# Attention in a transformer kernel: two of eight heads take their exponential on ScalarE straight from the score banks

### What is the reference?

```python
    NEG = -9000000000000000.0
    B, N, H, HD = 128, 128, 8, 16
    q = split_heads(x @ Wq + bq)
    k = split_heads(x @ Wk + bk)
    v = split_heads(x @ Wv + bv)
    scores = jnp.einsum('bhqd,bhkd->bhqk', q, k) / np.float32(np.sqrt(HD))
    scores = jnp.where(adj[:, None, :, :] > 0, scores, jnp.float32(NEG))
    attn = jax.nn.softmax(scores, axis=-1)
    out = jnp.einsum('bhqk,bhkd->bhqd', attn, v)
```

### Which lines change?

Queries are scaled by -0.25 rather than 0.25, and the mask constant changes its sign, so that the banks hold the negative scores. VectorE takes the minimum in place of the maximum. For heads 0 to 5 it writes minimum minus negative score, which is score minus maximum as before, and ScalarE takes their exponential in place. For heads 6 and 7 ScalarE reads the bank itself, one instruction per head, with scale -1 and the minimum as its bias per row, and writes the result to `probs`. TensorE waits for these reads (`bank_read`) before it writes the fourth bank for the next tile; the other three are guarded by the subtraction, as before.

```diff
+    SR = 3
...
-        dve.tensor_scalar(qb[:], cols[:, 0:1], 0.25, None, ALU.mult).then_inc(prep, 1)
+        dve.tensor_scalar(qb[:], cols[:, 0:1], -0.25, None, ALU.mult).then_inc(prep, 1)
...
-            dve.tensor_scalar(negmask[:, q], adj[:, q], 0.0, NEG, ALU.is_le, ALU.mult).then_inc(s["mask_ready"], 1)
+            dve.tensor_scalar(negmask[:, q], adj[:, q], 0.0, -NEG, ALU.is_le, ALU.mult).then_inc(s["mask_ready"], 1)
...
-            dve.tensor_reduce(smax[:].rearrange("p (r e) -> p r e", e=2), S_heads, AX_X, ALU.max).then_inc(s["max_done"], 1)
+            dve.tensor_reduce(smax[:].rearrange("p (r e) -> p r e", e=2), S_heads, AX_X, ALU.min).then_inc(s["max_done"], 1)
             wait(dve, "max_done", t + 1)
             wait(dve, "pt_ps", 2 * (t - 1))
-            dve.tensor_tensor(probs[:, b].rearrange("p (r e) k -> p r e k", e=2), S_heads,
-                              smax[:].rearrange("p (r e) -> p r e", e=2).unsqueeze(3).to_broadcast([P, 4, 2, P]),
-                              ALU.subtract).then_inc(s["sub_done"], 1)
+            dve.tensor_tensor(probs[:, b, 0:2 * SR].rearrange("p (r e) k -> p r e k", e=2),
+                              smax[:, 0:2 * SR].rearrange("p (r e) -> p r e", e=2).unsqueeze(3).to_broadcast([P, SR, 2, P]),
+                              S_heads[:, 0:SR], ALU.subtract).then_inc(s["sub_done"], 1)
...
-                act.activation(QT[:, q], M0[:, :], ACT.Identity, bias=qb[:], scale=0.25).then_inc(s["q_sb"], 1)
+                act.activation(QT[:, q], M0[:, :], ACT.Identity, bias=qb[:], scale=-0.25).then_inc(s["q_sb"], 1)
...
                 if has(t, 0, NT):
+                    wait(act, "max_done", t + 1)
+                    for h in range(2 * SR, H):
+                        last = act.activation(probs[:, j % 2, h], S_heads[:, h // 2, h % 2], ACT.Exp, bias=smax[:, h:h + 1], scale=-1.0)
+                    last.then_inc(s["bank_read"], 1)
                     wait(act, "sub_done", t + 1)
-                    pr = probs[:, j % 2]
+                    pr = probs[:, j % 2, 0:2 * SR]
                     act.activation(pr, pr, ACT.Exp).then_inc(s["exp_done"], 1)
...
                     for r in range(4):
                         rows = slice(32 * r, 32 * r + 32)
+                        if r == SR:
+                            wait(pe, "bank_read", t)
                         pe.matmul(S_heads[:, r], QT[rows, q, j * P:(j + 1) * P], KT[rows, q, :, j * P:(j + 1) * P],
                                   start=True, stop=False)
```

More of the change, by code:

```diff
@@ L121, in attention_phase @@
              "top_done", "eq_done", "keyed", "key_done", "pick_done", "rest_done", "rank_ps", "ranked", "slot_terms", "slot_sum", "slot_ready",
-             "s_ps", "max_done", "sub_done", "exp_done", "pt_ps", "pt_sb", "pv_ps", "o_sb", "on_ps", "rec_done", "norm_done"]
+             "bank_read", "s_ps", "max_done", "sub_done", "exp_done", "pt_ps", "pt_sb", "pv_ps", "o_sb", "on_ps", "rec_done", "norm_done"]
     s = {n: sem(n) for n in names}
```

### What does the profiler show before the change?

How to read it: one execution, slowest core, us unless ns; L and a number is a source line. 1 busy time by engine, 2 the same in 40 slices (tenths; PEclk the granted TensorE clock), 3 DMA queues, 4 the chain that set the end, 5 groups by cost and what they waited for, 6 DMA issues and landing times. The chain is left out here.

```text
span 1480.6 us, 35352 instructions
## 1 busy us (share of the span) xinstructions
PE 1243.9 (84%) x10081; PEld 741.0 (50%) x10082; DVE 1144.4 (77%) x2612; ACT 985.0 (67%) x1713; POOL 919.7 (62%) x921
## 2 busy tenths in 40 slices
PE   2899999999999999983797889799999999999300
PEld 1566666666666666662343444355555555555100
DVE  2688888898888889975586677477777777777298
ACT  1677767777677777762585678488888888888100
POOL 3245666766666676646665557088888888888500
PEclk9999999999999999996899999899999999999755
DMA  2011122222212222112254332122222222222099
GB/s 62 29 44 58 61 71 71 69 65 60 65 61 71 71 69 62 34 45 92 83 134 124 113 111 83 52 87 81 87 83 81 85 87 85 87 85 72 29 345 310
DMA packets 122010, 128.38 MB, mean 87 GB/s; under 512 B 15236, under 2 KB 91072, under 8 KB 121964
## 3 DMA queue, kind: packets, MB, share of 16 engines
q1 hardware_dynamic: 87916, 85.58, 19.4%
q0 software_dynamic: 17408, 33.87, 6.5%
q10 hardware_dynamic: 16640, 8.39, 1.9%
HBM read 66.39 MB, written 55.09 MB: 82 GB/s over the span
## 5 line engine op out<-in xcount | busy, mean ns | idle before, releaser
L933 DVE SCALAR_TENSOR_TENSOR h<-hid,h 128x512 f16<-128x512 f32 x416 | 282.4, 690 | 149.1 <-ACT h L913 146.8
L1202 POOL DMA_INDIRECT pairs_dram<-x_rows x288 | 309.6, 1075 | 80.1 <-issue 79.5
L874 PE MATMUL Z<-xTu,w 128*128 128x512 f16 x1248 | 294.9, 387 | 26.3 <-DMA xTu<-xT_dram 18.9
L885 PE MATMUL Y<-h,w 128*128 128x512 f16 x1248 | 289.1, 382 | 2.2 <-DVE h L933 2.1
L913 ACT ACTIVATE h<-hid 128x512 f16<-128x512 f32 x416 | 262.1, 630 | 39.9 <-ACT hid L924 6.2
L924 ACT ACTIVATE hid<-Z,biases 128x512 f32<-128x512 f32 x416 | 279.8, 673 | 0.0
L874 PEld LDWEIGHTS Z<-xTu,w 128*128 (+1 forms) x1248 | 119.9, 99 | 159.0 <-issue 34.6
L885 PEld LDWEIGHTS Y<-h,w 128*128 (+1 forms) x1248 | 122.5, 98 | 152.5 <-issue 5.6
L417 DVE TENSOR_REDUCE smax<-S 128x8 f32<-128x1024 f32 x128 | 155.8, 1217 | 47.0 <-PE S L640 47.0
L1027 POOL DMA_INDIRECT slots_dram<-x_rows,pair_slot x128 | 132.5, 1035 | 75.5 <-PE Z L874 39.3
L420 DVE TENSOR_TENSOR probs<-S,smax 128x1024 f32<-128x1024 f32 x128 | 156.8, 1225 | 16.0 <-DVE smax L417 3.5
(11 more groups left out here) (167 smaller groups left out, 2092.3 us busy)
## 6 DMA issues: line engine op xcount, KB each, us to landing
x_rows<-slots_dram SPq DMA_DIRECT2D x72, 260.0 KB, 2.7
y_pairs<-pairs_dram SPq DMA_DIRECT2D x32, 512.0 KB, 6.0
x_res<-in_x_dram SPq DMA_DIRECT2D x32, 256.0 KB, 3.2
adj<-in_adj_dram SPq DMA_DIRECT2D x32, 256.0 KB, 2.9
x_rows<-x SPq DMA_DIRECT2D x32, 256.0 KB, 2.7
xT_dram<-xT SPq DMA_DIRECT2D x32, 256.0 KB, 2.0
xTu<-xT_dram SPq DMA_DIRECT2D x32, 256.0 KB, 3.4
out_dram<-x_res ACTq DMA_DIRECT2D x16, 512.0 KB, 10.7
```

What stands on the lines that cost most here:

```text
L874: mm = pe.matmul(self.Z[:, c], self.w1[:, k, :, c * P:(c + 1) * P][:, e, :], self.xT[:, b, m], start=n == 0, stop=n == 2)
L885: mm = pe.matmul(self.Yt[:, b], self.w2[:, m, :, c][:, e, :], self.h16[:, b, k, c], start=c == 0 and n == 0, stop=c == FC - 1 and n == 2)
L933: dve.scalar_tensor_tensor(out=self.h16[:, b, 1, c], in0=self.hid[:, c], scalar=HS, in1=self.h16[:, b, 0, c], op0=ALU.mult, op1=ALU.subtra ...
L1202: pool.indirect_dma_start(pairs_dram, bass.IndirectOffsetOnAxis(ap=pair_of[n][:, j:j + 1], axis=0), y_sb[n][:, j], None, bounds_check=TOP ...
```

### How long did it take before?

| what | value |
|---|---|
| time, median of 3 runs | 1482.13 us (1482.02 to 1483.24) |
| profiled execution: its own time | 1482.58 us |
| profiled execution: span of the trace | 1480.6 us |
| busy over the span: TensorE, VectorE, ScalarE, GpSimd | 1243.9, 1144.4, 985.0, 919.7 us |
| busy between 400 and 500 us (attention): TensorE, VectorE, ScalarE, GpSimd | 93.43, 89.71, 71.43, 67.46 us |
| granted TensorE clock between 400 and 500 us | 1.00 |

### Did it help?

Change in run time: +0.28%.

| | before | changed |
|---|---|---|
| median of 13 runs each | 1482.02 us | 1486.08 us |
| ratio to before | | 1.0028, 95% interval 1.002 to 1.0037 |
| span of the profiled execution | 1480.6 us | 1484.3 us |
| busy, 400 to 500 us: TensorE, VectorE, ScalarE | 93.43, 89.71, 71.43 us | 96.55, 88.09, 77.55 us |

The kernel became slower by 4.1 us, or 0.28%. The groups by line of the changed kernel, 100 to 680 us, with shapes kept apart, answer to the earlier trace rows: after the bar stand busy time and the mean of one in ns, then the idle time before and what ended it.

A forecast was written before the change was run, and what follows sets the result against it. The prediction took TensorE to set the pace of the attention stage. ScalarE's exposed extra work, 16 us, less the 8 us of waits for the subtraction, gave 8 us slower: 1490 us, range 1476 to 1503.

The forecast's parts named there:

- TensorE sets the pace and hardly waits for the subtraction; only 8 us can come back.: Attention stage: TensorE's idle time before score matmuls is 7.7 us over 114 tiles; only that can come back directly.
- One head costs about 0.26 us, so ScalarE gets 0.3 us more per tile.: ScalarE, per tile: two heads add 0.52 us, the shortened exponential gives back some 0.23, leaving 0.3 us more.
- Two tiles of every four are exposed, 0.5 us per group, 16 us.: ScalarE's extra work delays TensorE, waiting for `oT`, in two tiles of four: 0.25 us each, 16 us over 32 groups.
- The way to the other side: Attention stage: VectorE sets the pace, tiles move up about 0.15 us, 19 us less, 1463 us; faster by over 0.2%: 0.25.

### Why was the prediction right, and where it was off?

The forecast was 1490 us, slower by 8; measured were 1486.08 us, slower by 4.1 (0.28%). The main cause of the slowdown is ScalarE's share of the change: about 0.3 us more per tile, placed behind a copy that waits for TensorE's transposes. So the two heads' reads of the fourth score bank end late, and TensorE, which writes that bank next, stands: 11.4 us between 100 and 680 us, a wait that the kernel before did not have. With VectorE's share alone, six heads subtracted and ScalarE's instructions left as they were (the scores of the last two heads left out), the kernel took 0.9941 of the time before. The full change took 1.0028. So ScalarE's share costs 0.87%, 12.9 us, and VectorE's share gives back 0.59%, 8.7 us. With the two heads moved ahead of that copy, and no work removed, the kernel took 0.9906.

- **"TensorE sets the pace and hardly waits for the subtraction; only 8 us can come back."** Right: 8.7 us with VectorE's share alone, of the 35 us by which its instructions became shorter (1225 to 955 ns, 128 times). That this is so near 8 is partly luck. Of TensorE's own wait of 7.7 us only 4.2 came back. ScalarE too had waited for the subtraction (0.53 us before one exponential), and an earlier exponential frees `oT` earlier; 3.9 us came back in the tile behind that wait.
- **"One head costs about 0.26 us, so ScalarE gets 0.3 us more per tile."** Right, in its parts too: in the tile shown the two heads hold ScalarE for 0.50 us (0.52 forecast), and the exponential became 0.20 us shorter (0.23). A single head lasts longer than the estimate from plain copies, 0.371 us, but neighbours overlap: two together take 0.62 us, and the next instruction starts 0.50 us after the first of them. The Trainium skill, "ScalarE: Activation LUTs", section "What ACT_TABLE_LOAD costs", says that a bias read per partition adds about 93 ns, that such an instruction takes about 280 ns plus 0.833 ns per element, and that neighbours overlap. An estimate by that is 387 ns for one head, and the trace's 371 agrees within 5%.
- **"Two tiles of every four are exposed, 0.5 us per group, 16 us."** This term was mis-sized: it measured 12.9 us, and part of that likeness is luck, since it is not even over the stage. The term puts 13 us into groups 4 to 29 and 2 into the first four groups; in the traces, against the kernel with VectorE's share alone, they hold 6.9 and 6.1. In groups 4 to 29 the third and fourth tile of a group became 0.31 us (6.40 against 6.09) and 0.24 us longer, much as assumed; but the first and second became 0.22 and 0.07 us shorter, so that 0.27 us per group is left and not 0.5. In groups 1 to 3, in which no routing tasks run yet, three tiles of four lose about 0.3 us and VectorE's saving is worth nothing. In the first group one tile loses 2.6 us.
- **What the prediction did not name** is the new wait for the fourth bank. The prediction had TensorE stand for the copy `oT`. In fact its weight loads waited less for `oT` than before (4.4 us against 23.8, between 100 and 680 us) and 11.4 us for the bank. In the steady part the two run out together: with the bank's wait taken away and the heads read from SBUF, TensorE waited for `oT` instead and the third tile took 6.45 us. In the first group the bank's wait is what costs: one tile took 9.49 us with it, 6.87 without it, as before the change, and 7.30 with the wait kept but the heads moved ahead of the copy.
- **The way to the other side**, that VectorE sets the pace and 19 us come off, fell: 0.288 us of needless work on VectorE in every tile cost 5.9 us, not 37.

Open remains how the two waits share the loss in the steady part, since only one of them was taken away alone.

### What carries over to other kernels?

Work that moves to another engine is priced at the place in that engine's list where it lands. Look for the row in front of that place: if the engine there waits for the very engine that sets the pace, put the new work, if it is ready by then, ahead of the wait, which can hide it, and not behind it, where it is added to the loop. Here that made 1.2% of the time; where the engine had no idle time in front, it made nothing. And read a stage in its regimes: here 26 steady groups gained 1.65 us together while the first four lost 5.75 us.

### What did the runs show of the hardware that was not expected?

TensorE's busy time rose though its work did not. The score matmuls are busy for 108.4 us between 100 and 680 us, against 81.1 before and 81.4 with the heads moved, and one of them takes 426 ns in all three. Their group by line in the kernel with the heads moved:

```profile
L645 PE MATMUL S<-KT,QT 32*128 32x256 f32 x912 | 81.4, 426 | 3.4 <-DVE probs L421 3.4
```

Eight records that overlap fill 0.71 us; broken in two by the hold they fill 1.39 in the steady tile shown. Without the wait for the bank they come to 81.4 us too. So TensorE's 96.55 busy us of 100 in the changed kernel are no sign of more work done. The Trainium skill, "Perfetto Trace Analysis", section "Identifying the Most-Contended Engine", does not count matmul busy time as a good measure of how close a kernel is to its limit, because matmuls are pipelined, and these rows agree that it is not.

A short hold early in the stage went with a longer slow start of TensorE: after 0.76 us of waiting the next matmuls were still at nearly double their later durations (2.07 against 1.13 us, 1.06 against 0.60). Both traces with this hold, of the changed kernel and of the one with added work on VectorE, show the third tile at 9.49 and 9.55 us, the four without it at 6.87 to 7.30. The granted clock reads 1.00, its upper level of 2.4 GHz, in those stretches of the changed kernel and the one before. The kernel with the heads read from SBUF helps to read this: its granted clock is 0.50, the lower level of 1.2 GHz, from 38.5 to 45.0 us, and there a score block takes the same 1.24 us and four transposes the same 1.06. So the lower level is the likely cause in the other kernels too, though their profiles do not show it; that the hold delayed the rise was not tested by itself.

Two heads took ScalarE 0.62 us from the score bank in PSUM (371 ns for one) and 0.68 us from an SBUF tile (395 ns). The bias was another tile too, and the wait for the bank was gone, so it is not shown that the source alone makes the difference.
